# VectorE's instruction order in a fused attention, sampling and recurrence kernel, and three places for x1

### What does this kernel compute?

```python
# x [64, 64, 512], cond [64, 512], D = 512, 16 heads of 32
def block0(x):                                   # attention, modulated by the condition
    scale, shift = split(cond @ W_emb + b_emb)
    xn = rms_norm(x, g_norm) * (1 + scale) + shift
    q, k, v = heads(xn @ W_qkv)
    q, k = rms_norm(q, g_q), rms_norm(k, g_k)
    o = softmax(q @ k.T * 32 ** -0.5) @ v
    return o + o @ W_out
def block1(x):                                   # linear sampling along D
    ix = (cond + 1) * 0.5 * 511
    i0 = clip(floor(ix)); w1 = ix - floor(ix)
    return (1 - w1) * x[..., i0] + w1 * x[..., i0 + 1]
x = x + block0(x)                                # "x1" in the kernel
x = x + block1(x)
x = x + gru_scan(cond, x, W_ih, W_hh, b_ih, b_hh)             # 64 steps
x = x + rk4_scan(cond, cond, x, coupling.T, bias)             # 64 steps, 4 stages each
```

### What was edited?

- VectorE in each slot: one chunk of E instead of two ahead of `low_qk` (none for pair 0), and `low_wr` between the two `weigh_taps` instead of behind them.
- The grid: `grid_middle` moves from slot 0 to the end of the setup, the first half of `grid_back` from the end of slot 2 to slot 1, the second half (`grid_rows`, which releases the store and reload of the indices) to the start of slot 2; `weights_of_taps` moves a little ahead.
- The last piece of the coupling matrix (`turn_coupling(3)`, `high_cp(3)`, `low_cp(3)`) moves ahead in slot 2 on three engines.
- The setup: the splits of W_qkv stand in another order, and g_q and g_k come with two DMAs from SP instead of eight from ACT.
- The last three pairs have x1 in three places (parts of `front`, and `qn`) instead of one for two and one for the last; their high and low parts wait for one sequence at a time.
- The written-out end is reordered on VectorE, ScalarE, GpSimd and TensorE.

```diff
-    x1_last = qn[...]
+    x1_last = [a.rearrange("p v n -> p (v n)").bitcast(F16).rearrange(...)
+               for a in (front[:, 0:2, :], front[:, 7:9, :], qn[:, :, :])]
     def x1_of(p):
-        return x1_last if p.n == NP - 1 else x1
+        return x1 if p.n < N2.n else x1_last[p.n - N2.n]
...
+        def grid_rows():
             dve.wait_ge(grid_step, 7)
             v.tensor_scalar(i0, i0, float(D - 2), None, ALU.min).then_inc(grid_step, 1)
             dve.wait_ge(grid_step, 8)
             v.tensor_copy(i0h, i0).then_inc(rows_ready, 1)
+
+        def grid_weight():
             v.tensor_tensor(w1, ix, i0, ALU.subtract).then_inc(w1_ready, 1)
...
# VectorE, slot
-            if tap:
-                build(tap, 0, (0, 1))
+            if tap and tap.n > 0:
+                build(tap, 0, (0,))
             if p := pair(-1):
                 low_qk(p, 0)
                 low_qk(p, 1)
             if tap:
-                build(tap, 0, (2, 3))
+                build(tap, 0, (1, 2, 3) if tap.n > 0 else range(KC))
+            if i == 1:
+                grid_back()
+            if i == 2:
+                grid_rows()
             sums_qk(qk, 0)
+            if i == 2:
+                low_cp(3)
+                grid_weight()
             if i == 0:
-                grid_middle()
                 low_wq(2 * KC + 2)
                 low_wq(2 * KC + 3)
...
-            if i == 2:
-                low_cp(3)
...
-            if i == 2:
-                grid_back()
...
             if tap:
                 weigh_taps(tap, 0)
+            if 0 <= i - WR_FROM < WR_PIECES:
+                low_wr(i - WR_FROM)
+            if tap:
                 weigh_taps(tap, 1)
             if i == 3:
                 seeds()
-            if 0 <= i - WR_FROM < WR_PIECES:
-                low_wr(i - WR_FROM)
...
# VectorE, setup
-        low_wq(0)
         means(X, None, FIRST2[0])
         modulation()
         newton(0, X)
-        low_wq(1)
+        low_wq(0)
         scale_x(FIRST2[0])
         modulate_first(FIRST2[0])
+        low_wq(1)
+        low_x_first(FIRST2[0])
         low_wq(2)
-        low_x_first(FIRST2[0])
...
+        grid_middle()
         for i in range(NP - 1):
             slot(*pairs_at(i))
# VectorE, written-out end (cut)
         least(N1)
-        subtract_least(N1)
+        build(N3, 1, (0, 1, 2))
         sums_qk(N0, 1)
...
+        build(N3, 1, (3,))
         low_o(N2)
+        subtract_least(N1)
+        low_qk(N0, 0)
+        low_qk(N0, 1)
         sum_p(N1)
         invert_sum(N1)
-        low_qk(N0, 0)
-        low_qk(N0, 1)
-        build(N3, 1, range(KC))
         residual(N2)
...
# GpSimd, end
         low_x1(N2)
-        norm_p(N0)
         pool.wait_ge(S_["hs_hi"], 1)
         nc.gpsimd.tensor_tensor(hs0[:, 1, :, :], ...)
         add_taps(N3, 0)
+        norm_p(N0)
         add_taps(N3, 1)
...
# TensorE
+            if i == 2:
+                turn_coupling(3)
             if p := pair(-1):
                 scores(p)
...
-            if i == 2:
-                turn_coupling(3)
...
         scores(N0)
+        sample(N3, 0)
         turn_p(N1)
-        sample(N3, 0)
         sample(N3, 1)
-        mix(N1, 0)
-        mix(N1, 1)
         pe.wait_ge(sub_done, short(N0))
...
+        mix(N1, 0)
+        mix(N1, 1)
+        cell_from_condition(0)
         turn_p(N0)
...
         proj(N0)
-        cell_from_condition(0)
         sample(N1, 0)
         sample(N1, 1)
         cell_from_condition(1)
-        cell_from_condition(2)
         sample(N0, 0)
         sample(N0, 1)
+        cell_from_condition(2)
```

More of the change, by code:

```diff
@@ L165, in attention_and_sampling @@
     stage = [room[k % 2][:, (2 + k // 2) * D:(3 + k // 2) * D] for k in range(4)]
-    x1_last = qn[:, :, :].rearrange("p v n -> p (v n)").bitcast(F16)\
-        .rearrange("p (v i c b t) -> p v i c b t", v=2, i=2, c=KC, b=2)
+    x1_last = [a.rearrange("p v n -> p (v n)").bitcast(F16).rearrange("p (v i c b t) -> p v i c b t", v=2, i=2, c=KC, b=2)
+               for a in (front[:, 0:2, :], front[:, 7:9, :], qn[:, :, :])]
     wq32 = Whh[:, :, :, :].rearrange("p i c n -> p (i c n)").bitcast(F32).rearrange("p (c n) -> p c n", c=KC)
@@ L189, in x1_of, with last_use @@
     def x1_of(p):
-        return x1_last if p.n == NP - 1 else x1
+        return x1 if p.n < N2.n else x1_last[p.n - N2.n]
+    def last_use(eng, p):
+        if p.n == N2.n:
+            eng.wait_ge(xy_T, NP)
+        elif p.n == N1.n:
+            eng.wait_ge(qkv_done, NP * 3)
+        else:
+            eng.wait_ge(qk_T, NP)
     def E_of(p, b):
@@ L279, in move_x1 @@
                 sp.wait_ge(last_blank, 1)
-            if p.n == NP - 1:
-                sp.wait_ge(last_blank, 2)
+            if p.n >= N2.n:
+                sp.wait_ge(last_blank, p.n - N2.n + 2)
             sp.wait_ge(x1_ready, p.n + 1)
-            moved = last_moved if p.n == NP - 1 else x1_moved
+            moved = last_moved if p.n in (N2.n, N0.n) else x1_moved
             cut = PART - 16
@@ L341, in _ @@
                 load_x(FIRST2[0])
+            if k == 0:
+                for at, g in ((10 * KC, g_q), (10 * KC + 1, g_k)):
+                    sp.dma_start(vrows[at:at + 1, :].rearrange("a (q n) -> a q n", n=DH),
+                                 g.rearrange("(a q n) -> a q n", a=1, q=1).broadcast_to([1, PART // DH, DH])).then_inc(rows_of_v_in, 16)
             if k == KC:
@@ L372, in blank @@
             else:
-                pool.wait_ge(qk_T, NP)
+                last_use(pool, p)
             nc.gpsimd.memset(x1_of(p)[:, 1, :, KC - 1, :, :], 0.0).then_inc(last_blank, 1)
@@ L404, in low_x1 @@
             x1 = x1_of(p)
-            pool.wait_ge(x1_hi, p.n * 2 + 2)
-            if p.n < NP - 1:
+            if p.n < N2.n:
+                pool.wait_ge(x1_hi, p.n * 2 + 2)
                 need(pool, samp_done, p.n * 2)
             for b in range(2):
+                if p.n >= N2.n:
+                    pool.wait_ge(x1_hi, p.n * 2 + b + 1)
                 last = nc.gpsimd.tensor_tensor(x1[:, 0, 1, :, b, :], of_b(p, b), x1[:, 0, 0, :, b, :], ALU.subtract)
@@ L449, in _ @@
         run(pool, slot)
-        blank(N0)
+        for p in (N2, N1, N0):
+            blank(p)
         low_x1(N2)
-        norm_p(N0)
         pool.wait_ge(S_["hs_hi"], 1)
@@ L473, in _ @@
             at += n
[L474 to L477, removed]
         nc.scalar.add_instruction(mybir.InstLoadActFuncSet(name=nc.get_next_instruction_name(), act_func_set_id=LN_EXP_SET))
@@ L569, in high_x1 @@
             x1 = x1_of(p)
-            act.wait_ge(x1_done, p.n * 2 + 2)
-            if p.n < NP - 1:
+            if p.n < N2.n:
+                act.wait_ge(x1_done, p.n * 2 + 2)
                 need(act, samp_done, p.n * 2)
             else:
-                act.wait_ge(qk_T, NP)
+                last_use(act, p)
             if p.n == 0:
@@ L577, in high_x1 @@
             for b in range(2):
+                if p.n >= N2.n:
+                    act.wait_ge(x1_done, p.n * 2 + b + 1)
                 a(x1[:, 0, 0, :, b, :], of_b(p, b)).then_inc(x1_hi, 1)
@@ L611, in slot @@
                 squares_qk(pair(0), 0)
+            if i == 2:
+                high_cp(3)
             if p := pair(-3):
@@ L630, in slot @@
                 high_cp(0)
-            if i == 2:
-                high_cp(3)
             if (p := pair(-1)) and p.n > 1:
@@ L659, in _ @@
         guess(0, X)
-        for k in range(1, KC):
-            high_wq(k)
+        high_wq(1)
         keep_rs(FIRST2[0])
         squares_x(FIRST2[1])
+        high_wq(2)
+        high_wq(3)
         high_wq(KC)
+        high_x(FIRST2[0])
         high_wq(KC + 1)
-        high_x(FIRST2[0])
         keep_xT(FIRST2[0])
@@ L683, in _ @@
         high_p(N2, 1)
-        exps_at_once(N1)
         high_v(N0)
@@ L688, in _ @@
         high_qk(N0, 1)
+        exps_at_once(N1)
+        high_x1(N2)
+        act.wait_ge(sc_done, NP)
+        a(hs0[:, 0, :, :], condT[:, :, :]).then_inc(S_["hs_hi"], 1)
         high_p(N1, 0)
         high_p(N1, 1)
-        high_x1(N2)
         exps_at_once(N0)
-        act.wait_ge(sc_done, NP)
-        a(hs0[:, 0, :, :], condT[:, :, :]).then_inc(S_["hs_hi"], 1)
         act.wait_ge(S_["marked"], 2)
@@ L935, in slot @@
                 low_p(p, 1)
+            if i == 3:
+                weights_of_taps()
             if p := pair(-1):
@@ L941, in slot @@
                 low_cp(1)
-            if i == 3:
-                weights_of_taps()
             sums_qk(qk, 1)
@@ L999, in _ @@
             low_wq(k)
+        grid_middle()
         for i in range(NP - 1):
             slot(*pairs_at(i))
-        build(N3, 0, (0, 1))
+        build(N3, 0, (0,))
         low_qk(N1, 0)
         low_qk(N1, 1)
-        build(N3, 0, (2, 3))
+        build(N3, 0, (1, 2, 3))
         sums_qk(N0, 0)
         least(N1)
-        subtract_least(N1)
+        build(N3, 1, (0, 1, 2))
         sums_qk(N0, 1)
@@ L1024, in _ @@
         least(N0)
+        weigh_taps(N3, 0)
         subtract_least(N0)
```

(25 more changed lines are left out.)

### Where does the old version spend its time?

How to read it: one execution, slowest core, us unless ns; L and a number is a source line. 1 busy time by engine, 2 the same in 40 slices (tenths; PEclk the granted TensorE clock), 3 DMA queues, 4 the chain that set the end, 5 groups by cost and what they waited for, 6 DMA issues and landing times.

```text
span 1606.9 us, 95997 instructions
## 1 busy us (share of the span) xinstructions
PE 1525.0 (95%) x42395; PEld 1356.1 (84%) x42395; DVE 1361.6 (85%) x3317; ACT 942.8 (59%) x2884; POOL 685.1 (43%) x851
## 2 busy tenths in 40 slices
PE   5799999999999999699999999999999999999995
PEld 3476767777777777699999999999999999999994
DVE  6778888888888887668999898988899998989897
ACT  6567677777766765245555555555555555555553
POOL 2335555544554553533433443343443443343331
PEclk8999999999999999899999999999999999999998
DMA  6111122222222213100000000000000000000000
GB/s 220 29 55 55 56 58 55 62 62 75 71 68 68 61 36 107 34 6 14 14 15 15 15 14 13 13 15 15 15 14 13 14 14 15 14 14 14 12 15 16
DMA packets 106658, 59.88 MB, mean 37 GB/s; under 512 B 77368, under 2 KB 91872, under 8 KB 106240
## 3 DMA queue, kind: packets, MB, share of 16 engines
q1 hardware_dynamic: 106144, 53.70, 13.0%
q10 hardware_dynamic: 96, 0.02, 0.0%
HBM read 33.71 MB, written 11.60 MB: 28 GB/s over the span
## 4 chain that ended last, share of the span: by engine, by line
PE 85%; DVE 8%; issue 5%; ACT 1%; DMA 0%; POOL 0%; ACTq 0%; DVEq 0%; POOLq 0%
PE psB L1365 33%; PE psA L1394 15%; PE psQ L1083 10%; PE psA L1399 7%; PE psQ L1124 7%; PE psO L1154 5%; PE psA L1092 2%; PE psO L1142 2%; PE psB L1106 2%; DVE first L716 1%; DVE front L724 1%; DVE first L719 1%; DVE room L737 1%; PE psQ L1179 0%; DVE PT L776 0%
## 5 line engine op out<-in xcount | busy, mean ns | idle before, releaser
L1365 PE MATMUL psB<-first,Wx 128*128 128x64 f16 x9216 | 292.3, 193 | 4.7 <-issue 3.8
L1394 PE MATMUL psA<-ts,Cp 128*128 128x64 f16 x8192 | 283.7, 193 | 11.5 <-ACT ts L1433 10.9
L1365 PE MATMUL psB<-first,Whh 128*128 128x64 f16 x9072 | 286.7, 193 | 0.9
L1365 PEld LDWEIGHTS psB<-first,Wx 128*128 128x128 f16 x9216 | 279.5, 98 | 5.8 <-issue 5.5
L1365 PEld LDWEIGHTS psB<-first,Whh 128*128 128x128 f16 x9072 | 273.9, 98 | 1.8 <-issue 1.7
L1083 PE MATMUL psQ<-Wx,front 128*128 128x512 f16 x1152 | 269.7, 384 | 4.6 <-DVE front L896 3.9
L1394 PEld LDWEIGHTS psA<-ts,Cp 128*128 128x128 f16 x8192 | 258.4, 98 | 13.1 <-ACT ts L1433 11.8
L1433 ACT ACTIVATE ts<-qst 128x256 f16<-128x256 f32 x192 | 80.1, 417 | 314.3 <-DVE qst L1536 314.3
L1083 PEld LDWEIGHTS psQ<-Wx,front 128*128 128x128 f16 x1152 | 111.3, 99 | 124.2 <-issue 7.1
L1399 PE MATMUL psA<-ts,Cp 128*128 128x64 f16 x4096 | 163.2, 194 | 0.3
L1674 POOL TENSOR_TENSOR en<-rz,dn 128x256 f32<-128x256 f32 x64 | 46.7, 729 | 257.0 <-issue 256.1
(11 more groups left out here) (187 smaller groups left out, 3008.1 us busy)
## 6 DMA issues: line engine op xcount, KB each, us to landing
front<-in_x SPq DMA_DIRECT2D x32, 256.0 KB, 2.7
rows<-rows_dram SPq DMA_DIRECT2D x64, 128.0 KB, 2.9
out<-ot SPq DMA_DIRECT2D x512, 16.0 KB, 1.8
x<-x SPq DMA_DIRECT2D x31, 224.0 KB
Whh<-in_L_cond_W_qkv SPq DMA_DIRECT2D x12, 256.0 KB, 7.6
room<-in_L_cond_W_hh SPq DMA_DIRECT2D x12, 256.0 KB, 2.9
room<-in_L_cond_W_ih SPq DMA_DIRECT2D x12, 256.0 KB, 2.8
wih_dram<-front SPq DMA_DIRECT2D x12, 256.0 KB, 3.0
```

Source lines behind the costliest of these rows:

```text
L1365: last = mm(o, W_[:, i, c, g * PART:(g + 1) * PART], src[:, j, c, :], start=False, stop=False, skip_group_check=True)
L1394: mm(psF[:, s % 2, m, :], Cp[:, i, c, m * PART:(m + 1) * PART], ts_[:, 0, c, :], start=(c == 0 and m == 0 and i == 0), stop=False, skip_gr ...
```

### How long did it take before?

| what | before |
|---|---|
| time, median of 3 | 1607.8 us |
| profiled execution, its own time | 1608.79 us |
| its span | 1606.9 us |
| PE busy, share of the span | 1525.0 us, 95% |
| DVE busy, share of the span | 1361.6 us, 85% |
| ACT busy, share of the span | 942.8 us, 59% |
| POOL busy, share of the span | 685.1 us, 43% |
| mean granted TensorE clock | 0.985 |

### Did it help?

The kernel now needs 2.3% less time.

The changed kernel takes 1568.7 us (median of 4 runs, 1567.16 to 1571.5) against 1607.85 us before: a ratio of 0.9773, 95% interval 0.9755 to 0.9791. The profiled execution has a span of 1565.3 us against 1606.9, and the mean granted clock is 0.993 against 0.985.

A forecast was written before the change was run, and what follows sets the result against it. The prediction took TensorE to bound the slots, so gains must come from its waits. Its terms, 12 + 6 + 2 + 4 = 24 us, gave 1584 us, 8 times in 10 between 1575 and 1595, with chance 0.93 of faster.

The forecast's parts named there:

- 12 for the steady slots: Steady slots: TensorE's regular wait for the scores of the low part should go nearly everywhere, about 12 us.
- 8 for slots 2 and 3: Slot 3: 5 us of waits for indices plus 1 us of slow products; slot 2: 2 us for the coupling piece.
- 4 for the end: End: reordering shortens some TensorE waits of 3.6, 3.1 and 3.8 us and moves others, 4 us.
- 12.7 us of waits in 24 slots: Steady slots: TensorE's wait for scores of the low part of q and k, 0.5 us each.
- Both take some half microsecond off the path: Steady slots, VectorE: moving one chunk and moving the weight split each bring the low part some half microsecond earlier.
- VectorE's later work would not suffer: Slots, VectorE: the moved chunk delays what comes behind it little, since all of it starts earlier.
- The feared way to slower: Three chunks behind the low part delay later work, 29 slots grow 0.5 us each, 1614 us; chance of slower 0.04.
- The late indices: Slot 3: VectorE stands 2.75 us for reloaded indices, TensorE waits 5.09 us; releasing them a slot earlier gains 5 us.
- 1 us for products that run slowly behind the gap: Slot 3: products running slowly behind TensorE's wait add 1 us more of gain.
- The setup was counted as nothing: Setup: the new order fills waits that other splits filled before, 0 to 1 us, counted as nothing.
- The scans were left out of the sum: Scans: only the first 690 us are touched, so the sum has no term for them.

### Why the direction was forecast right and the size too small

The forecast was a gain of 24 us, added up from 12 for the steady slots, 8 for slots 2 and 3 and 4 for the end; the gain was 39.1 us. All three places were the right ones and all three terms were too small: they measured 15.4, 11.1 and 10.9 us.

**The main cause is the order of VectorE between two slots, and it was named.** In the kernel before, TensorE waited 0.5 us in each slot with the scores for the low part of q and k. With one chunk of E (the 0/1 matrix that samples, built in four compares) moved behind that part and the weight split moved into an idle time of VectorE, slots 5 to 29 fell from 19.21 to 18.61 us each, 15.0 us in all. With both moves undone these 25 slots took 480.2 us, as before, and the kernel 1582.6 us against 1568.7 us for the whole change.

**The failed step there is the size of the term.** The prediction put 12 us on it, from 12.7 us of waits in 24 slots. These waits left out the first of the 25 slots, and slot 4 gained 0.4 us besides. And the gain of a slot is 0.60 us, not 0.53: the scores began 0.55 us behind the end of the projection before them, and now begin 0.06 us ahead of it. Over the 25 slots TensorE's idle time fell from 15.7 to 2.5 us and its busy time by 1.8 us, at a clock of 1.00 both times.

**"Both take some half microsecond off the path" was wrong of both in opposite ways.** The moved chunk alone brought the low part 1.0 us earlier, the moved split alone 0.3 us, and both together 1.0 us, since VectorE then waits for ScalarE's high part. So the chunk alone carries the gain: with only the weight split put back, the 25 slots took the same 465.2 us and the kernel 1570.4 us; with only the chunk put back they took 472.0 us, 6.8 of the 15.0 us lost, and the kernel 1579.1 us. The chunk is dearer than its 0.35 us, because the second of two begins while GpSimd modulates x, and then takes 1.14 us. The Trainium skill says in "SBUF — State Buffer", section "Who interferes with whom", that a VectorE operation such as this compare can take a pair of ports that it shares with GpSimd, and that whichever comes second is blocked until the first is done. The trace agrees: 0.35 us for the chunk ahead of GpSimd's operation, 1.14 us for the one behind its start, and each of 72 chunks that met one ended 0.14 to 0.15 us behind its end.

**That VectorE's later work would not suffer held.** The feared way to slower, three chunks that delay the sums and the attention's low parts by 0.5 us a slot, did not come: counted from the transposes of the slot, the sums of squares began 5.6 us in before and 5.4 us in after, the attention's low parts 6.8 and 6.2 us.

**Slots 2 and 3 were forecast as 8 us and gave 11.1.** The late indices were the right cause: with the grid of indices made late again, and two chunks of the first pair put back ahead of the low part, the two slots took 45.4 us instead of 37.0, TensorE waiting 7.5 us at the scores of slot 3. The waits shrank by 7.8 us (9.8 to 2.0). The prediction allowed 1 us for products that run slowly behind the gap. They were 3.3 us: the same products kept TensorE busy for 38.3 us at a granted clock of 0.89 and for 35.0 us at 1.00.

**The setup was counted as nothing, and gave nothing:** slot 2 began at 49.9 us before and at 50.0 us after (48.5 to 50.5 us in the six other kernels, five of them with the setup wholly as changed).

**The end was the largest single miss, and the step that failed most: 4 us forecast, 10.9 measured** (9.2 from the last transposes of q and k to the scans, 1.7 in slots 30 and 31). The prediction read the waits, and took less than half of them as gained. Slow products behind these waits, nearly half of what the end gave, were left out of the term without a reason: its idle time fell from 13.7 to 9.2 us, and its busy time from 38.85 to 34.1 us because the clock went from 0.90 to 1.00. The row of the output product showed it before (4.27 us instead of 2.84 us behind a wait of 2.5 us). With only the end and the places of x1 as they were, the end took 52.2 us again, at a clock of 0.87, and the kernel 1578.4 us. In the Trainium skill, "TensorE: Matmul & The Clock Gate", section "What's actually happening", the two levels are 1.2 and 2.4 GHz and a recently idle TensorE gets the lower. The traces agree: before, four stretches of 5 us between 630 and 685 us had a mean granted clock of 0.66 to 0.71, and in the 5 us ahead of each TensorE was idle for 1.5 to 2.5 us; after, the whole end had 1.00. Three other kernels with the same new end had one lower stretch in it (clock 0.96), so some 1 us of this gain comes and goes by the execution.

**The scans were left out of the sum, rightly by their code.** They took 924.9 us before and 920.5 us after in the profiled executions. But in eight kernels with the same scans they took 916.9 to 926.8 us, so these 4 us cannot be put down to the change. Nor can their start, the first 18 us of which ran at a clock of 0.93 before and 1.00 after: of five kernels with the new end, three had 0.91 there.

The sum as it should have stood: 15.4 us for slots 4 to 29, 11.1 for slots 2 and 3, and 10.9 for the end with slots 30 and 31, 37.4 us against 39.1 us between the medians. Undone one by one, the order in the slots, the grid and the end give back 13.9, 5.7 and 9.7 us by the medians, 29.3 us; that the parts add up is shown by the slots of the traces, not by these times.

### What carries over to other kernels?

Where one engine bounds a pipelined loop and waits once in each turn, look at what stands ahead of the releasing instruction on the other engine: work that nobody needs yet goes behind it, and work that fits an idle time goes there. Two such moves on one chain do not add; measure each with the other undone before crediting it. Count a wait of TensorE at more than its length: read the granted clock and the busy time of the same products in its stretch, since in the two stretches here the slow products cost 3.3 us beside 7.8 us of waits, and 4.7 us beside 4.5 us. And take a per-slot wait from all slots, and add what the product overlaps once it no longer waits: here 0.53 us of wait in a slot gave 0.60 us.

### What was not expected of the hardware?

- The same compare of 128 x 512 f16 took 0.35 us and 1.14 us within one slot, by whether GpSimd's operation had begun. In 72 of 72 cases the long ones ended 0.14 to 0.15 us behind the end of that operation; this holds too where the compare's record starts less than 0.01 us ahead of GpSimd's.
- Unchanged code differed by up to 9.9 us from profile to profile: the scans took 916.9 to 926.8 us. Of the eight executions, five had a granted clock of 0.83 to 0.87 in the scans' first 10 us (922.1 to 926.8 us), three had 1.00 there (916.9, 920.2 and 920.5 us). Differences of a few microseconds are better read from the slots of the trace than from the total.
- The idle time of the end does not tell its clock by itself: 0.87 to 0.90 with 12.4 to 13.7 us of idle time, but 1.00 with 9.1 and 9.2 us and 0.96 with 8.7 to 8.9 us. What decides between 1.00 and 0.96 was not found.
